# Graph attention kernel on one core: a new order of jobs for the first two graphs and for the last, four output buffers, and a second queue for the first query stack

## The diff under test

The first graph's jobs get a table of their own (FIRST) that carries it through the first half of H2 before iteration -1, whose table (SECOND) ends the first graph and brings the second as far as H1; the other iterations' table (PLAN) shifts H1, S2, H2, Q1 and AX among the pairs. The first graph's adjacency is loaded in four column pieces behind x, and turned in four banks that the attention uses later. S2 and S3 are two-chunk jobs. The first query stack is issued by ScalarE's queue while SyncE issues the keys. Outputs have four buffers in place of two, the ring of probabilities five in place of six. In the last graph and in the drain, scores stand ahead of the turns, and VectorE takes two of four copies in place of one. The query stack of the second head group is issued behind the third output store, save in the last graph.

```diff
+CHUNKS = {**{j: 1 for j in range(JOBS)}, AX: 4, AX + 1: 4, H1: 2, H1 + 1: 2, H2: 4, H2 + 1: 4,
+          S2: 2, S2 + 1: 2, S3: 2, S3 + 1: 2}
 
 
 PLAN = {
-    0: [(1, H1, 1, 2), (1, H1 + 1, 1, 2)],
-    1: [(0, Q1, 0, 1), (1, S2, 0, 1)],
-    2: [(1, S2 + 1, 0, 1), (1, H2, 0, 2)],
-    3: [(1, H2 + 1, 0, 2), (1, H2, 2, 4)],
-    4: [(1, H2 + 1, 2, 4)],
-    5: [(1, S3, 0, 1), (1, S3 + 1, 0, 1)],
+    0: [(1, S2, 0, 2)],
+    1: [(1, S2 + 1, 0, 2), (1, H2, 0, 2)],
+    2: [(1, H2 + 1, 0, 2)],
+    3: [(1, H2, 2, 4), (1, H2 + 1, 2, 4)],
+    4: [(0, Q1, 0, 1)],
+    5: [(1, S3, 0, 1), (1, S3 + 1, 0, 1), (1, S3, 1, 2), (1, S3 + 1, 1, 2)],
     6: [(1, OUT3, 0, 1), (1, OUT3 + 1, 0, 1)],
     7: [(1, OUT3 + 2, 0, 1), (1, OUT3 + 3, 0, 1)],
     8: [(2, ADJ_T, 0, 1)],
     9: [(1, X_T, 0, 1), (1, X_T + 1, 0, 1), (2, ADJ_T + 1, 0, 1)],
     10: [(1, K0, 0, 1), (1, Q0, 0, 1)],
     11: [(1, V, 0, 1), (1, V + 1, 0, 1), (2, ADJ_T + 2, 0, 1)],
-    12: [(1, K1, 0, 1), (2, ADJ_T + 3, 0, 1)],
-    13: [(2, AX, 0, 4)],
-    14: [(2, AX + 1, 0, 2)],
-    15: [(2, AX + 1, 2, 4), (2, H1, 0, 1), (2, H1 + 1, 0, 1)],
+    12: [(2, AX, 0, 3), (2, ADJ_T + 3, 0, 1)],
+    13: [(1, K1, 0, 1), (2, AX, 3, 4), (2, AX + 1, 0, 2)],
+    14: [(2, AX + 1, 2, 4)],
+    15: [(2, H1, 0, 1), (2, H1 + 1, 0, 1), (2, H1, 1, 2), (2, H1 + 1, 1, 2)],
 }
-FIRST_PAIR = min(p for p in PLAN for off, *_ in PLAN[p] if off == 2)
+
+
+FIRST = {
+    8: [(2, ADJ_T, 0, 1), (2, ADJ_T + 1, 0, 1), (2, ADJ_T + 2, 0, 1), (2, ADJ_T + 3, 0, 1)],
+    9: [(2, AX, 0, 1), (2, AX + 1, 0, 1)],
+    10: [(2, AX, 1, 2), (2, AX + 1, 1, 2)],
+    11: [(2, AX, 2, 3), (2, AX + 1, 2, 3)],
+    12: [(2, AX, 3, 4), (2, AX + 1, 3, 4)],
+    13: [(2, H1, 0, 1), (2, H1 + 1, 0, 1), (2, H1, 1, 2), (2, H1 + 1, 1, 2)],
+    14: [(2, S2, 0, 1), (2, S2 + 1, 0, 1), (2, S2, 1, 2), (2, S2 + 1, 1, 2)],
+    15: [(2, H2, 0, 2), (2, H2 + 1, 0, 2)],
+}
+SECOND = {
+    0: [(1, H2, 2, 4), (1, H2 + 1, 2, 4)],
+    1: [(1, S3, 0, 1), (1, S3 + 1, 0, 1), (1, S3, 1, 2), (1, S3 + 1, 1, 2)],
+    2: [(1, OUT3, 0, 1), (1, OUT3 + 1, 0, 1)],
+    3: [(1, OUT3 + 2, 0, 1), (1, OUT3 + 3, 0, 1)],
+    4: [(2, ADJ_T, 0, 1), (2, ADJ_T + 1, 0, 1)],
+    5: [(1, X_T, 0, 1), (1, X_T + 1, 0, 1)],
+    6: [(2, ADJ_T + 2, 0, 1)],
+    7: [(1, K0, 0, 1), (1, Q0, 0, 1)],
+    8: [(1, V, 0, 1), (1, V + 1, 0, 1)],
+    9: [(1, K1, 0, 1), (2, ADJ_T + 3, 0, 1)],
+    10: [(2, AX, 0, 2)],
+    11: [(2, AX, 2, 4)],
+    12: [(2, AX + 1, 0, 2)],
+    13: [(2, AX + 1, 2, 4)],
+    14: [(2, H1, 0, 1), (2, H1 + 1, 0, 1)],
+    15: [(2, H1, 1, 2), (2, H1 + 1, 1, 2)],
+}
+
+LAST = {0: [(0, Q1, 0, 1)]}
...
-QKVO = ((1, (-1, 0), (-1, 1)), (0, (-1, 1), (-1, 3)), (2, (-1, 2), (-1, 4)), (3, (-1, 4), (-1, 5)))
-GCN_AT, ORDER_BIASES_AT, BIASES_AT = (-2, 12), (-2, 12), (-2, 13)
+QKVO = ((1, (-2, 13), (-2, 13)), (0, (-2, 14), (-2, 14)), (2, (-2, 14), (-2, 15)), (3, (-1, 0), (-1, 5)))
+GCN_AT, ORDER_BIASES_AT, BIASES_AT = ((-2, 11), (-2, 12), (-2, 12)), (-2, 11), (-2, 12)
...
-    SOFT = 6
-
-    VECTOR_HEAD, ACT_COPIES = 0, GROUP - 1
+    SOFT = 5
...
-        out_sb = sb("out_sb", [P, 2, F])
+        out_sb = sb("out_sb", [P, NT, F])
...
+            plan = {-2: FIRST, -1: SECOND, B - 1: LAST}.get(b, PLAN)
+            return [((b, off), j, lo, hi) for off, j, lo, hi in plan.get(pair, []) if b < B and exists((b, off))]
...
+                    if key[0] == 0 and j < AX:
+
+                        bank_of[key], had_bank[key] = None, None
...
+            k = bank_of[b + off, j]
+            return w_ps[j] if k is None else job_ps[k]
...
+        def by_vector(g, slot):
+
+            return slot % GROUP == 0 or (g == B - 1 and slot % GROUP == 2)
...
-            sp.dma_start(adj_in[:], adj_v[0]).then_inc(adj_loaded, 16)
+
             sp.dma_start(x_in[:], x_v[0]).then_inc(x_loaded, 16)
+            for t in range(NT):
+                sp.dma_start(adj_in[:, :, t * P:(t + 1) * P], adj_v[0, :, :, t * P:(t + 1) * P])\
+                    .then_inc(first_adj_loaded[t], 16)
+            for n, v in enumerate((b1, b2, bq, bk)):
...
-                if exists((b, 1)):
+                if exists((b, 1)) and not (starting((b, 1)) and (g, t) == (0, "q")):
...
-                stack_group(b - 1, 1, "q")
+                if b == B - 1:
+                    stack_group(b - 1, 1, "q")
                 copy_v(b - 1, 1)
                 store((b, -1), 1)
                 store((b, -1), 2)
+                if b < B - 1:
+                    stack_group(b - 1, 1, "q")
                 store((b, -1), 3)
...
-                    sp.dma_start(out_v[b + off, :, t, :], out_sb[:, t % 2, :]).then_inc(out_stored[t % 2], 16)
+                    sp.dma_start(out_v[b + off, :, t, :], out_sb[:, t, :]).then_inc(out_stored[t], 16)
...
+                    for c in range(lo, hi):
+                        if by_chunk is not None:
+                            pe.wait_ge(job_done, finished(graph, by_chunk[c]))
+                        for t in range(2):
+                            n = 2 * (j - (S2 if j < H2 else S3)) + t
+                            for i, m in ((0, 0), (0, 1), (1, 0)):
+                                last = pe.matmul(bank[:, t * F:(t + 1) * F], hids[i][:, c, n * P:(n + 1) * P],
+                                                 w_gcn[m][:, layer, c, :], start=(c == 0 and t == 0 and i + m == 0),
+                                                 stop=(c == FC - 1 and t == 1 and i == 1))
...
+                    if b >= B - 1:
+
+                        scores(b, first)
+                        turn(b, first)
+                        scores(b, second)
+                        out_product(b, second)
+                        turn(b, second)
+                        context(b, second)
+                        turn_reciprocals(b, second)
...
+            def stack_first_queries():
+
+                act.wait_ge(job_done, ended[0, Q0])
+                for term in (2, 3, 0, 1):
+                    act.dma_start(stack["q"][DH * term:DH * (term + 1), 0:GROUP, :].bitcast(F32),
+                                  qk["q"][term % 2][:, 0, :].bitcast(F32)).then_inc(stack_ready[0], 16)
...
+                    if b >= B - 1:
+                        mask_scores(b, first)
+                        copy_turned(b, first)
+                        mask_scores(b, second)
+                        copy_reciprocals(b, second)
+                        residual2(b, second)
+                        normalise_context(b, second)
+                        moments2(b, second)
+                        variance2(b, second)
+                        normalise2(b, second)
```

More of the change, by code:

```diff
@@ L180, in gcn_attention_kernel @@
         x_loaded, adj_loaded = sem("x_loaded"), sem("adj_loaded")
+        first_adj_loaded = [sem(f"first_adj_loaded{t}") for t in range(NT)]
         mask_loaded = [sem(f"mask_loaded{t}") for t in range(NT)]
@@ L183, in gcn_attention_kernel @@
         v_ready = [sem(f"v_ready{g}") for g in range(GROUPS)]
-        out_stored = [sem(f"out_stored{k}") for k in range(2)]
+        out_stored = [sem(f"out_stored{t}") for t in range(NT)]
         x_hi, x_lo, xb_ready, res_ready = sem("x_hi"), sem("x_lo"), sem("xb_ready"), sem("res_ready")
@@ L227, in pairs @@
             if b == -2:
-                return range(FIRST_PAIR, PAIRS)
+                return range(min(FIRST), PAIRS)
             return range(DRAIN_SLOTS // 2 if b == B else PAIRS)
         def units_in(b, pair):
-            return [((b, off), j, lo, hi) for off, j, lo, hi in PLAN[pair] if b < B and exists((b, off))]
+            plan = {-2: FIRST, -1: SECOND, B - 1: LAST}.get(b, PLAN)
+            return [((b, off), j, lo, hi) for off, j, lo, hi in plan.get(pair, []) if b < B and exists((b, off))]
         def jobs_in(b, pair):
@@ L254, in gcn_attention_kernel @@
                             del scalar_ended[key]
-                        free_banks.append(bank_of[key])
+                        if bank_of[key] is not None:
+                            free_banks.append(bank_of[key])
         def finished(graph, j):
@@ L267, in bank_for @@
             b, off = graph
[L268 to L275, removed]
+            k = bank_of[b + off, j]
+            return w_ps[j] if k is None else job_ps[k]
+        def by_vector(g, slot):
+            return slot % GROUP == 0 or (g == B - 1 and slot % GROUP == 2)
+        vector_copied, scalar_copied = {}, {}
+        for g in range(B):
+            for slot in range(SLOTS):
+                n = g * SLOTS + slot + 1
+                vector_copied[g, slot] = sum(by_vector(*divmod(k, SLOTS)) for k in range(n))
+                scalar_copied[g, slot] = n - vector_copied[g, slot]
         def split_target(j):
@@ L295, in _ @@
         def _(sp):
[L297 removed]
             sp.dma_start(x_in[:], x_v[0]).then_inc(x_loaded, 16)
+            for t in range(NT):
+                sp.dma_start(adj_in[:, :, t * P:(t + 1) * P], adj_v[0, :, :, t * P:(t + 1) * P])\
+                    .then_inc(first_adj_loaded[t], 16)
```

(72 more changed lines are left out.)

13 lines of the change are left out of this document (6 added, 7 removed).

## What the kernel has to compute

```python
# x: (16, 512, 256), adj: (16, 512, 512), all float32; 8 heads of 32 features
def gcn(x, adj, W, b):
    return einsum('bnm,bmh->bnh', adj, x @ W) + b

h = relu(gcn(x, adj, W1, b1))
h = relu(gcn(h, adj, W2, b2))
x = layernorm(x + gcn(h, adj, W3, b3))

q, k, v = (split_heads(einsum('bse,fe->bsf', x, W) + b) for W, b in ((Wq, bq), (Wk, bk), (Wv, bv)))
scores = (q @ k.T) * 32 ** -0.5 * (adj + adj)          # the adjacency multiplies the scores
ctx = merge_heads(softmax(scores) @ v)
out = layernorm(x + einsum('bse,fe->bsf', ctx, Wo) + bo)
```

## Baseline

| | before |
|---|---|
| time, median of 3 | 1212.19 us (1210.04 to 1216.92) |
| the profiled execution's own time | 1217.85 us |
| its span | 1216.0 us |
| TensorE busy | 1172.0 us (96%) |
| VectorE busy | 922.1 us (76%) |
| ScalarE busy | 774.2 us (64%) |
| first score matmul | 79.6 us into the span |
| one exponential, ScalarE | 717 ns, and 193 ns for its accumulator read |
| one copy of turned probabilities | 589 ns on ScalarE (384 of them), 681 ns on VectorE (128) |
| one mask and maximum, VectorE | 687 ns |

### One profiled run, no edit

One profiled execution on the slowest core, in us unless ns is written; L12 is line 12 of the kernel. 1 busy time (PEld: TensorE's weight loads), 2 busy tenths in 40 slices (PEclk: granted clock), 3 DMA queues, 4 the chain that ended last, 5 costly groups with the idle time before them and its releaser, 6 DMA issues.

```text
span 1216.0 us, 29969 instructions
## 1 busy us (share of the span) xinstructions
PE 1172.0 (96%) x10706; PEld 1010.5 (83%) x10706; DVE 922.1 (76%) x2607; ACT 774.2 (64%) x1764; POOL 331.7 (27%) x906
## 2 busy tenths in 40 slices
PE   6779999999999999999999999999999999999987
PEld 5668888888888888888888888888888888888765
DVE  3547778787777878788787877878777787877776
ACT  3136667667576666666666666766757666666665
POOL 4103132231323223132231413223141322312131
PEclk8889999999999999999999999999999999999989
DMA  6093955919376490946729295591938649093760
GB/s 212 1 163 46 177 85 71 184 31 184 55 145 113 62 189 26 189 64 102 155 47 187 38 179 79 76 182 33 186 49 158 99 65 189 23 140 62 111 99 18
DMA packets 91585, 129.99 MB, mean 107 GB/s; under 512 B 7336, under 2 KB 42288, under 8 KB 91440
## 3 DMA queue, kind: packets, MB, share of 16 engines
q1 hardware_dynamic: 91440, 128.09, 59.2%
HBM read 44.18 MB, written 8.39 MB: 43 GB/s over the span
## 4 chain that ended last, share of the span: by engine, by line
PE 89%; DVE 3%; DMA 3%; ACT 2%; issue 1%; SPq 1%; POOL 0%; POOLq 0%; DVEq 0%; ACTq 0%
PE job L403 43%; PE turn L525 17%; PE ctx_ps L550 10%; PE score L508 9%; PE ctx_ps L578 4%; PE ctx_ps L561 3%; PE job L447 2%; DMA q_stack<-q_l 1%; DVE hids_l L845 1%; PE job L480 1%; ACT y L638 1%; DMA out<-out_sb 1%; DVE hids_h L843 1%; SPq L338 1%; DMA x_in<-in_x 1%
## 5 line engine op out<-in xcount | busy, mean ns | idle before, releaser
L626 ACT ACTIVATE probs<-probs,shift 128x512 f32<-128x512 f32 x512 | 365.8, 717 | 66.0 <-POOL shift L954 65.8
L724 DVE CUSTOM_DVE_ANT_0 probs<-score,mask 128x512 f32<-128x512 f32 x512 | 332.4, 687 | 85.7 <-PE score L508 82.8
L954 POOL TENSOR_SCALAR shift<-rowmax 128x1 f32<-128x1 f32 x512 | 109.6, 214 | 710.6 <-DVE rowmax L724 709.3
L525 PE MATMUL turn<-ident,probs 128*128 128x128 f32 x2048 | 280.6, 274 | 8.4 <-ACT probsT L614 7.4
L525 PEld LDWEIGHTS turn<-ident,probs 128*128 128x128 f32 x2048 | 239.2, 141 | 38.4 <-ACT probs L626 11.0
L614 ACT ACTIVATE probsT<-turn 128x512 f32<-128x512 f32 x384 | 226.1, 589 | 64.7 <-PE turn L525 64.7
L508 PE MATMUL score<-k_stack,q_stack 128*128 128x512 f32 x512 | 185.4, 441 | 8.5 <-DMA q_stack<-q_l 6.3
L550 PE MATMUL ctx_ps<-probsT,v_use 128*32 128x128 f32 x4096 | 139.2, 277 | 0.0
L550 PEld LDWEIGHTS ctx_ps<-probsT,v_use 128*32 128x32 f32 x4096 | 104.6, 110 | 21.9 <-issue 21.8
L648 ACT ACTIVATE prod_h<-job 128x512 fp32r<-128x512 f32 x96 | 57.4, 598 | 86.6 <-PE job L403 86.6
L638 ACT ACTIVATE y<-job,b_cols 128x512 f32<-128x512 f32 x64 | 44.0, 687 | 103.6 <-PE job L403 103.6
(11 more groups left out here) (102 smaller groups left out, 2459.8 us busy)
## 6 DMA issues: line engine op xcount, KB each, us to landing
adj_in<-in_adj SPq DMA_DIRECT2D x16, 1024.0 KB, 16.2
mask<-in_adj SPq DMA_DIRECT2D x64, 256.0 KB, 8.7
k_stack<-k_h SPq DMA_DIRECT2D x64, 256.0 KB, 5.6
k_stack<-k_l SPq DMA_DIRECT2D x64, 256.0 KB, 8.1
q_stack<-q_h SPq DMA_DIRECT2D x64, 256.0 KB, 9.7
q_stack<-q_l SPq DMA_DIRECT2D x64, 256.0 KB, 10.9
x_in<-in_x SPq DMA_DIRECT2D x16, 512.0 KB, 14.7
v_use<-v_new SPq DMA_DIRECT2D x32, 256.0 KB, 12.3
```

Source lines behind the costliest of these rows:

```text
L525: last = pe.transpose(turn_ps[k % 2][:, c * P:(c + 1) * P], probs[:, ring, c * P:(c + 1) * P], ident[:])
L626: act.activation(ring, ring, ACT.Exp, bias=shift[:, k % 8:k % 8 + 1], scale=SCORE_SCALE, accum_out=rowsum[:, step % 2, h:h + 1]).then_inc( ...
L724: dve.tensor_tensor_reduce(probs[:, soft(b, i), :], score_ps[i % 2][:], mask[:, t, :], 1.0, float(np.finfo(np.float32).min), ALU.mult, ALU ...
L954: pool.tensor_scalar(shift[:, h:h + 1], rowmax[:, h:h + 1], -SCORE_SCALE, None, ALU.mult).then_inc(shift_ready, 1)
```

## On the chip

The edit saved 1.0% of the run time.

The changed kernel takes 1201.21 us (median of 4, 1200.08 to 1201.78), the kernel before 1214.56 us in the same comparison (1210.04 to 1217.93): ratio 0.990, interval 0.9878 to 0.9922. That is 13.4 us less; the forecast was 16.0 us less, and 1201.21 us lies inside its range. The profiled execution took 1201.78 us, its span is 1199.6 us.

A forecast was written before the change was run, and what follows sets the result against it. The prediction took TensorE to bound the kernel where most time goes, so gains come only at the two ends: 1212.2 - 10.5 (start) - 5.5 (end) = 1196 us, range 1184 to 1208.

The forecast's parts named there:

- the start: Before the first scores: shorter TensorE waits for adjacency, chained prologue and query stack, plus a little clock, together 10.5 us less.
- the end: Last graph, 8.3 us open on TensorE: four output buffers, scores ahead of turns, half the copies on VectorE, 5.5 us less.
- the 14 full iterations can gain nothing: Middle of the kernel: TensorE busy 72.66 of 73 us, no matmul added or removed, jobs only reordered; gain nothing.
- The first adjacency: Start: x loaded first, adjacency in quarters into four idle banks, AX begins earlier; 2.5 us off a 6.3 us wait.
- The chained prologue: Start: two-chunk S2 and S3 products begin on the first half, weight turns fill gaps; 3 us less.
- The wait for the query stack: Before the first scores, 6.3 us: K0 and Q0 earlier, queries on a second queue; 5 us less.
- the busier of the two: Last graph: ScalarE taken as busier than VectorE, so moving copies to VectorE shortens the loop; part of the 5.5 us.
- The feared other side: Full iterations: moved Q1 or S2 makes TensorE wait, 1.5 us in each of 15 graphs, giving 1218 us; slower given 0.05.

## Looking back

### Why the total held though its parts did not

The forecast was 1196 us in 1184 to 1208; the kernel takes 1201.2, 13.4 us less than before. The direction and, roughly, the size of the sum held, its terms mostly did not. That the total held is luck: about 7 us came from a place where nothing was forecast, and they stand in for the start and the end, which brought less than forecast.

The main cause of the measured gain is a wait in every graph that has another behind it: TensorE's for VectorE's split of the second hidden half (H2+1) ahead of the third layer's first product (S3). It cost 0.52 us in each of 15 graphs. The change does two things against it: another job (Q1) now stands between H2 and S3, and S3 begins with the half that is ready earlier. With the first alone undone the kernel took 1200.85 us, no more than the changed one's 1201.21; with both undone 1208.62 us, the period back at 72.10 us from 71.57. That is 7.4 of 13.4 us. So S3's order is enough by itself. Whether Q1 in between would be enough too is not shown: the changed kernel was not run with S3's order alone undone. In the kernel before, moving the last half of H2 one pair earlier took the wait away, but the period fell to 71.88 us only.

This is the step that failed: "the 14 full iterations can gain nothing", argued from TensorE being busy 72.66 of 73 us. They gained 0.52 us each. The busy share hid it. The records of matmuls overlap (0.28 us each, one started every 0.12 us), so a gap of 0.55 us between two starts shows as 0.28 us idle. The prediction's rows of TensorE's waits cover only the first 110 us and the end. Over the whole span of before TensorE's waits for these splits are 8.5 us in 19 pieces, of which 4.7 us in 5 pieces lie in the first 110. The other 14 pieces, 3.8 us, are about one for each of the remaining iterations, and the starts of the matmuls give the price, 0.53 us a piece.

The start was forecast at 10.5 us. The first score came 6.7 us earlier in the profiles, but with the old prologue put back into the changed kernel the time rose by only 3.4 us, to 1204.57 (1202.62 to 1206.45).

- The first adjacency, 2.5 us forecast: right in size. The first product (AX) starts at 9.2 us in place of 11.5. The wait for the load itself fell only from 6.3 to 5.9 us; the rest came behind it, where TensorE had waited 1.0 and 0.7 us for splits of the turned adjacency.
- The chained prologue, with each product started on the half that is ready, 3 us forecast: too high. The first key copy is issued 2.7 us earlier than with the old prologue at the same clock, and 2.3 us of that are the adjacency's. With the chunks undone the kernel took 1201.61 us, 0.4 us more. The profiles of before and of changed are 8.0 us apart at that copy. The other 5.3 us go with the granted clock, 0.83 between 10 and 30 us in the profiled execution of before and 1.00 in the two others with that prologue. The Trainium skill, "TensorE: Matmul & The Clock Gate", under "What's actually happening", says that the clock is set to half or full by how busy TensorE has been. The trace of before agrees in that its clock is 0.67 between 50 and 60 us, where TensorE waits 2.7 us for the normalised rows. It agrees in part only: with the old prologue put back, a wait of 3.54 us in the last graph left the clock at 1.00.
- The wait for the query stack, 5 us forecast: wrong. The wait fell by 0.5 us only, and the second queue lost time: with the queries back behind the keys on one queue the kernel took 1199.85 us, 1.4 us less. The copies keep all 16 DMA engines full at 136 to 141 GB/s on one queue or two; on two, the load of x and the copy of V, issued right behind the keys, run beside the queries and no longer after them. The Trainium skill, "DMA: Bandwidth & Descriptors", under "Queues, rings and completion order", says that SyncE's and ScalarE's queues are rings on the same 16 engines; the measurement agrees. The prediction did name that the same bytes must move, and did not price it: from the first key copy to the first score it takes 18.4 to 18.5 us in three profiles with one queue, and 19.3 to 20.5 us in seven with two.

The end was forecast at 5.5 us, and from the first score of the last graph on it got 1.1 us longer. The forecast mechanisms are there: four output buffers and a second copy on VectorE bring 1.3 to 2.5 us, VectorE's wait of 2.6 us for a buffer still being stored is gone, and the interleaving (scores ahead of the turns) saves time from the second pair on. But in the first pair the score now stands ahead of the turns, and its query stack lands 3.5 us later than TensorE gets there. TensorE idles, and in the profile its clock falls to 0.66 for the pair that follows. With the old order in that one pair the kernel took 1195.81 us, 5.4 us less than the changed one; without any interleaving 1198.16 us, 3.0 us less. So the interleaving cost 3.0 us net and saves 2.4 us without its first pair. One reading was wrong besides: the prediction called ScalarE the busier of the two, but its row has VectorE at 38.25 us and ScalarE at 37.18.

The feared other side, a wait for the second query stack or for H1's split in every graph, did not come: the full iterations of the changed kernel show no wait of TensorE at all.

What is left of the 13.4 us is not shown one by one: 7.4 for the split's wait and 3.4 for the prologue, less 3.0 for the interleaving and 1.4 for the second queue, make 6.4 (the first three are uncertain by about 1 us each, as the kernel before measured 1213.42 us beside them and 1214.56 beside changed). The other 7.0 us are, by the cuts of the traces, 1.3 to 2.5 for the buffers and copies at the end, 1.9 in graph 14 (one half of H1, 1.4 us, was done in the prologue, where TensorE waits anyway) and 1.1 in graph 0. No run isolated these three, and 1.5 to 2.7 us stay open. The changing clock in the old prologue is a candidate for them: of ten runs of before taken together, the fastest (1211.66 us) has the highest mean clock, 0.994, and the slowest (1218.05 us) the lowest, 0.988.

### What to carry to other kernels

Price a bound engine (here TensorE) by the starts of its instructions and by its waits over one whole period, not by its busy share: 0.5 us per period was hidden under 99.5% busy, and fifteen periods made it the largest term. Where work is reordered so that something waiting for a DMA comes first, look at what used to run while the DMA landed; putting one pair back into the old order was worth 5.4 us here. A second queue did not help where one already kept the DMA engines full: it let loads that nobody waited for run beside the urgent copy, which the order in one queue had kept ahead of them.

### What the runs showed of the hardware

An idle stretch can cost more than its length, but not in every execution. In the changed kernel 3.54 us of idle TensorE were followed by a pair of 7.29 us at a granted clock of 0.66. With the old prologue the same wait of 3.54 us left the clock at 1.00, and the same pair took 4.97 us. Without the idle stretch the clock stayed at 1.00 too.

The clock in the first 60 us is not the same in every execution: 0.83 between 10 and 30 us in the profile of before, 1.00 in two other kernels with nearly that prologue. The times go with it in part: the old prologue in the changed kernel spread over 3.8 us in 4 runs and the changed kernel over 1.7 us, but the kernel before with one unit moved spread over 2.0 us only.

The stretch of copies from 128 partitions into stacks ran at 136 to 141 GB/s with all 16 DMA engines full, and a window of 1.9 us with mostly loads from memory at 359 GB/s with the same share.
